# A decoder layer on eight cores: inputs laid out by partition, loads in two groups with a wait between, statistics by halves, power-of-two scales by integer arithmetic

## The chip, the cores and the metric

One Trainium2 chip, all eight cores. Each core runs the same program on its own two of the 16 batch elements; weights and constants are copied to every core, and no core talks to another. The metric is the device time in microseconds (us) of the slowest core. How the host lays out its arrays is not part of that time.

## The reference, cut to what matters

```python
# x: (16, 512, 256); ctx_1024: (16, 64, 256); all weights 256 x 256, all float32
x = x + attn(layernorm(x), Wq, bq, Wk, bk, Wv, bv)      # causal, one head of width 256
x = x + xattn(layernorm(x), ctx, ctx, ctx)              # gelu(x @ ctx.T) * (x @ ctx.T) @ ctx
x = x + ffn(layernorm(x), weight)                       # Hadamard, 4-bit rows, ternary weight
# attn:
q = x @ Wq.T + bq ; k = x @ Wk.T + bk ; v = x @ Wv.T + bv
att = softmax(where(causal, q @ k.T * 256**-0.5, -max)); out = att @ v
```

Both kernels use that q k^T is, up to terms that are constant along a row of the softmax, xn (Wq^T Wk) xn^T plus a bias: M = Wq^T Wk is computed once, on the chip, and keys are then the normalised input itself.

## The kernel before, in words

Each core has B = 2 batch elements of 512 rows, in NT = 4 tiles of 128 rows; the width C = 256 is KC = 2 blocks of 128. Every engine has its own list of calls, written out by hand at the end of its block; that list alone sets the engine's order, and semaphores join the engines. Products in nearly full precision are made from fp16 parts: a high part and the rest, `m_hi` and `m_lo`, `xT_hi` and `xT_lo`, and so on, so each product is three TensorE matmuls.

The part that the change touches is the start, up to the first product with M:

- SyncE (SP) issues fourteen loads one behind the other, none of which waits. `bq`, `wk`, `wq`, the two halves of x of batch 0 and `wvT` come first. Rows in DRAM are of 256 values, so a partition of a 128x512 tile is filled by two runs of 1 KB.
- TensorE runs 7 matmuls on zeros (`keep_warm`), then M into one PSUM bank (`combined_weights`), then `query_bias` (Wk^T bq), two sums over partitions with a matrix of ones (`weight_total`), 3 more matmuls on zeros, the 8 transposes of the normalised x (`input_transposes`), and then `query(0)`: 4 matmuls with `m_hi` and 4 with `m_lo` in turns on `xT_hi`, and 4 on `xT_lo`, all 128x512. Then come `ternary_sums`, `value(0)` and `scores(0)`.
- VectorE takes statistics of x by halves of two tiles (`input_stats`), but the variance of all four tiles at once; the largest value of each row of M (`rows_of_m`) stands between the two halves. `largest_m` and `largest_wv` feed the sums; `m_scales` masks the total to its exponent, takes a reciprocal and multiplies, which gives a power of two `wsc`. Then follow `input_shift`, two tiles of `normalise_input`, the scale of Wv and `m_low`.
- ScalarE normalises the tiles 2 and 3, makes `m_hi` (`m_high`), `xT_hi` (`input_hi`), then `wv_hi` and `wv_scaled`.
- GpSimd (POOL) computes the reciprocal root (`input_rstd`), `wv_lo`, and `xv` = x + bv.

Everything behind `query(0)` (attention of both batches, cross attention and quantised product in five units of tiles) keeps its order and its sizes. The names in rows: `st` statistics, `redm` row maxima of M, `redw` of the bias, `red_m`, `red_v` what the ones matrix sums, `pw` the masked total, `warm` the zeros, `bank` any PSUM bank, `idf` the identity for transposes.

## Time and profile before

| | before |
|---|---|
| device time, median of 3 runs | 78.64 us (78.33 to 78.83) |
| the profiled execution, its own time | 78.26 us |
| its span on the slowest core (core 0) | 76.5 us |
| spans of the eight cores | 73.8 to 76.5 us |
| busy on core 0: PE, DVE, ACT, POOL | 63.1, 58.1, 40.4, 26.7 us |

The profiled execution took 78.26 us, of which 1.76 us lie outside the span from the first to the last instruction. PE is TensorE's matmuls, PEld its weight loads, DVE is VectorE, ACT ScalarE, POOL GpSimd; SPq is SyncE's issue of DMAs. A start time counts from the span's start. A float32 matmul shows as two records, so four of them stand as x8. Shares of busy time are averages over stages with different limits; the chain of waits and the timeline of a stage tell which engine is last there.

### The profile page before, as it was taken

The page shows a single profiled execution, that of the slowest core. Times are in us where ns is not written, and L with a number is a line of the kernel's source. Part 1 is how long each engine was busy: PE and PEld are TensorE (multiplying, and loading weights), DVE is VectorE, ACT ScalarE, POOL GpSimd, SP SyncE. Part 2 cuts the span into 40 slices and gives each one's busy share as a digit, 9 for nine tenths or more (in the row PEclk, how much of TensorE's full clock was granted, in tenths as well). Part 3 has the DMA queues.
Part 4 walks back from the last instruction along what each step waited for, and adds up shares of the span by engine and source line. Part 5 has one row for each costly group of instructions (what it writes and reads, how often), then busy time and mean ns, then how long its engine had stood idle before and what let it go on. Part 6 is the DMA issues. An engine that isn't in the chain of part 4 may idle for free.

```text
span 76.5 us, 1185 instructions; the slowest of 8 cores (73.8 to 76.5 us)
## 1 busy us (share of the span) xinstructions
PE 63.1 (83%) x390; PEld 45.3 (59%) x390; DVE 58.1 (76%) x160; ACT 40.4 (53%) x86; POOL 26.7 (35%) x35
## 2 busy tenths in 40 slices
PE   3923996999999999999999999989999957186420
PEld 1303886383489765599859988958986834072100
DVE  3000339948779699899799899998999999989860
ACT  6000000568453989925569897682378745764500
POOL 2000005000895000003920033966917394269500
PEclk9999999999999999999999999999999999965555
DMA  0599989400000000000000000000000000300443
GB/s 0 95 231 233 247 239 278 124 29 0 0 0 9 0 0 0 0 0 4 0 4 9 0 0 0 0 0 0 0 0 0 0 9 4 133 0 0 137 148 126
DMA packets 4549, 3.93 MB, mean 51 GB/s; under 512 B 704, under 2 KB 4544, under 8 KB 4544
## 3 DMA queue, kind: packets, MB, share of 16 engines
q1 hardware_dynamic: 4544, 3.87, 18.6%
...
HBM read 2.82 MB, written 1.05 MB: 51 GB/s over the span
## 4 chain that ended last, share of the span: by engine, by line
PE 47%; DVE 31%; DMA 7%; ACT 6%; issue 4%; SPq 1%
PE bank L853 37%; DMA wq_sb<-in_wq 7%; DVE st L541 4%; PE bank L899 4%; DVE amax L745 3%; DVE x L719 3%; DVE sums L728 2%; PE bank L964 2%; DVE gated_h L713 2%; DVE rstd_q L743 2%; PE bank L860 2%; DVE qinv L752 2%; ACT L447 2%; DVE qs L747 2%; DVE st L589 1%
## 5 line engine op out<-in xcount | busy, mean ns | idle before, releaser
L302 POOL TENSOR_TENSOR rstd<-var,mhalf 128x2 f32<-128x2 f32 (+1 forms) x10 | 6.5, 655 | 23.9 <-DVE var L588 19.5
L541 DVE BATCH_NORM_STATS2 st<-x 128x6 f32<-128x512 f32 x10 | 6.9, 696 | 6.3 <-DMA x<-in_x 6.3
L385 ACT ACTIVATE xn<-x,shift,rstd 128x256 f32<-128x256 f32 x6 | 3.2, 590 | 12.2 <-DVE shift L568 12.2
L297 POOL TENSOR_TENSOR rstd<-var,mhalf 128x4 f32<-128x4 f32 x2 | 2.1, 1026 | 11.5 <-DVE var L557 11.4
L853 PE MATMUL bank<-had,uT 128*128 128x128 f32 x32 | 5.2, 304 | 0.9 <-ACT uT L452 0.9
L853 PE MATMUL bank<-wk_sb,wq_sb 128*128 128x256 f32 x8 | 3.8, 650 | 2.6 <-DMA wq_sb<-in_wq 2.6
L422 ACT ACTIVATE prob<-bank,ebias,exp_scale 128x128 f32<-128x128 f32 (+3 forms) x8 | 4.9, 619 | 1.5 <-DVE ebias L684 1.5
L860 PE MATMUL bank<-warm 128*128 128x512 bf16 x10 | 4.6, 627 | 1.2 <-DVE warm L545 1.2
L460 ACT ACTIVATE rounded<-bank,rnd,qinv 128x256 f32<-128x256 f32 x8 | 4.2, 565 | 2.5 <-DVE qinv L752 2.5
L853 PE MATMUL bank<-v_hi,pT_hi 128*128 128x256 f16 x20 | 5.5, 273 | 0.0
L853 PE MATMUL bank<-v_hi,pT_lo 128*128 128x256 f16 x20 | 5.5, 273 | 0.0
L853 PE MATMUL bank<-v_lo,pT_hi 128*128 128x256 f16 x20 | 5.5, 272 | 0.0
L853 PEld LDWEIGHTS bank<-had,uT 128*128 128x128 f32 x32 | 4.4, 207 | 1.8 <-issue 1.8
L318 POOL TENSOR_TENSOR sums<-x 128x256 f32<-128x256 f32 x6 | 4.3, 734 | 1.9 <-DVE x L719 1.9
L853 PEld LDWEIGHTS bank<-wk_sb,wq_sb 128*128 128x128 f32 x8 | 2.5, 330 | 4.0 <-issue 3.5
L310 POOL TENSOR_TENSOR xv<-x,bv_sb 128x1024 f32<-128x1024 f32 x2 | 4.7, 2348 | 0.0
L853 PE MATMUL bank<-xT_hi,q_hi 128*128 128x128 f16 (+3 forms) x16 | 4.7, 299 | 0.0
L853 PE MATMUL bank<-xT_lo,q_hi 128*128 128x128 f16 (+3 forms) x16 | 4.7, 299 | 0.0
L853 PE MATMUL bank<-xT_hi,q_lo 128*128 128x128 f16 (+3 forms) x16 | 4.7, 299 | 0.0
L414 ACT ACTIVATE v_hi<-bank 128x512 f16<-128x512 f32 x4 | 2.4, 597 | 4.2 <-PE bank L853 4.2
L853 PE MATMUL bank<-ctx_sb,gated_h 128*128 128x256 f32 x16 | 4.4, 388 | 0.2 <-DVE gated_h L713 0.2
L853 PE MATMUL bank<-ternT,qT 128*128 128x256 f16 x16 | 3.4, 340 | 1.3 <-ACT qT L466 1.3
...
## 6 DMA issues: line engine op xcount, KB each, us to landing
out_y<-yout SPq DMA_DIRECT2D x3, 256.0 KB, 2.2
x<-in_x SPq DMA_DIRECT2D x2, 256.0 KB, 7.3
...
wk_sb<-in_wk SPq DMA_DIRECT2D x1, 256.0 KB, 4.5
wq_sb<-in_wq SPq DMA_DIRECT2D x1, 256.0 KB, 5.2
wvT_sb<-in_wvT SPq DMA_DIRECT2D x1, 256.0 KB, 8.8
wfT_sb<-in_wffnT SPq DMA_DIRECT2D x1, 256.0 KB, 10.2
cT_sb<-in_ctxT SPq DMA_DIRECT2D x1, 256.0 KB, 8.8
```

Source lines behind the costliest of these rows:

```text
L302: nc.gpsimd.tensor_tensor(rstd[k][u][:], var[k][u][:], mhalf[:, 0:UNITS[u][2]], ALU.pow)\
L310: nc.gpsimd.tensor_tensor(xv[b][:], xb[b][:], bv_sb[:].unsqueeze(1).broadcast_to([P, NT, C]), ALU.add)\
L318: nc.gpsimd.tensor_tensor(sums[b][:, span(u), j, :], x3[b][:, span(u), 0:P], x3[b][:, span(u), P:2 * P], op).then_inc(sums_ready[u], 1)
L385: nc.scalar.activation(xn0[b][:, i, :], xb[b][:, i, :], ACT.Identity, bias=shift0[b][:, i:i + 1], scale=rstd0[b][:, i:i + 1]).then_inc(xn0 ...
L414: nc.scalar.activation(v_hi[b][:, 2 * j:2 * j + 2, :], bank(b, j)[:].rearrange("p (i c) -> p i c", i=2), ACT.Copy, scale=V_SCALE).then_inc ...
L422: nc.scalar.activation(prob[b][:, i, 0:w], score_bank(b, i)[:, 0:w], ACT.Exp, bias=ebias[b][:, i:i + 1], scale=exp_scale[:, 0:1], accum_ou ...
L460: nc.scalar.activation(rounded[u][:, j, :], place_a(u)[:, j * C:(j + 1) * C], ACT.Identity, bias=rnd[:, 0:1], scale=qinv[u][:, j:j + 1]).t ...
L541: return nc.vector.bn_stats(dst.rearrange("p i s -> p (i s)"), src[:, first:first + 2, :].rearrange("p i c -> p c i"))
L719: nc.vector.tensor_tensor(x3[b][:, span(u), :], place_a(u).rearrange("p (i c) -> p i c", i=n), x2[b][:, span(u), :], ALU.add).then_inc(x3_ ...
L853: ins = mm(out, a, b, start=(first and j == 0), stop=(last and j == len(pairs) - 1))
L860: mm(WF_BANK[:], warm[:, 0:P], warm[:], start=True, stop=True)
L899: ins = nc.tensor.transpose(bank(b, kc)[:, i * P:(i + 1) * P], xn0[b][:, i, kc * P:(kc + 1) * P], idf[:])
```

## The change

It does the following.

1. **Layout.** The host stores x, y and all weights so that what a partition needs lies in one piece: a load of a 128x512 tile has rows of 2 KB in place of two of 1 KB. Identity and `bq` are one array (`early`), and `bv`, the Hadamard signs, the fp16 identity and the mask are another (`late`).
2. **Loads.** SP issues `wk`, `wq` and the two halves of x of batch 0, waits until `wq` and both halves have landed, and only then issues `wvT`, x of batch 1 in halves, `late`, `wffnT`, `ctxT` and `ctx`. ScalarE's queue issues `early` ahead of its first work.
3. **Statistics.** Variance, reciprocal root and shift of batch 0 go by halves; ScalarE now takes tiles 0 and 1, VectorE 2 and 3. Each tile has its own semaphore, and its transposes wait for that one.
4. **Scale of M.** M's two blocks lie in two banks, each with its own row maxima, which the ones matrix sums unreduced, in three matmuls in place of one. The power of two comes from integer arithmetic on the exponent, without a reciprocal. `m_hi` moves from ScalarE to VectorE, in two blocks; `m_lo` is in two blocks.
5. **Scale of Wv.** It comes from the sum of squares, which ScalarE takes (`value_weights_norm`), in place of the maximum that VectorE took.
6. **TensorE's order.** 11 matmuls on zeros first and none later (7 and 3 before); `query` runs the four `m_hi` products, then the four `m_lo`, then `xT_lo`; `value(0)` stands ahead of `ternary_sums`.

SP's queue. Before:

```order
L259 DMA bq_sb<-in_bq 128x2
L260 DMA wk_sb<-in_wk 128x2x256
L261 DMA wq_sb<-in_wq 128x2x256
L264 DMA x<-in_x 128x2x256 x2
L265 DMA wvT_sb<-in_wvT 128x2x256
L266 DMA idf<-in_ident 128x128
L267 DMA x<-in_x 128x4x256
```

In the changed kernel, with what each waits for:

```order
L263 DMA wk_sb<-in_wk 128x512
L264 DMA wq_sb<-in_wq 128x512
L261 DMA x<-in_x 128x512 x2
L270 DMA wvT_sb<-in_wvT 128x512 [waits ld_x0_1,ld_x0_0,ld_wq]
L261 DMA x<-in_x 128x512 x2
```

`wvT` and all that stands behind it moved behind a wait for the first x.

TensorE, from the start to the first product with M. Before:

```order
L860 MATMUL bank<-warm 128x512 x7
L853 MATMUL bank<-wk_sb,wq_sb 128x256 x4
L853 MATMUL bank<-bq_sb,wk_sb 128x1 x4
L885 MATMUL bank<-red_m,ones 128x1
L885 MATMUL bank<-red_v,ones 128x1
L860 MATMUL bank<-warm 128x512 x3
L899 MATMUL bank<-idf,xn_0 128x128 x8
```

In the changed kernel, where `early_sb` is identity and `bq`, and `sqv` the sum of squares of Wv:

```order
L869 MATMUL bank<-warm 128x512 x11
L862 MATMUL bank<-wk_sb,wq_sb 128x256 x4
L862 MATMUL bank<-early_sb,wk_sb 128x1 x4
L916 MATMUL bank<-early_sb,xn_0 128x128 x2
L895 MATMUL bank<-redm,ones 128x1 x2
L897 MATMUL bank<-redw_min,ones 128x1
L916 MATMUL bank<-early_sb,xn_0 128x128 x6
L902 MATMUL bank<-sqv,ones 128x1
L862 MATMUL bank<-xT_hi,m_hi 128x512 x4
```

The sums of M moved between the first tile's transposes and the rest, the sum for Wv behind the transposes, and the three later matmuls on zeros are gone.

VectorE, from the second half of the statistics to M's scale. Before:

```order
L604 TENSOR_REDUCE redm<-bank 128x1
L541 BN_STATS st_0<-x 128x6
L557 TENSOR_SCALAR var_0<-st_0 128x4
L609 TENSOR_REDUCE redw<-bank 128x1
L610 SCALAR_TENSOR_TENSOR red_m<-redm,redw 128x1
L615 TENSOR_REDUCE redv<-wvT_sb 128x1
L616 TENSOR_SCALAR red_v<-redv 128x1
L620 TENSOR_SCALAR pw_m<-bank 128x1
L622 RECIPROCAL pinv_m<-pw_m 128x1
L627 TENSOR_SCALAR wsc_m<-pinv_m 128x1
```

In the changed kernel:

```order
L545 BN_STATS st_0<-x 128x6
L561 TENSOR_SCALAR var_0<-st_0 128x2
L609 TENSOR_REDUCE redm<-bank 128x1
L573 SCALAR_TENSOR_TENSOR shift_0<-st_0,rstd_0 128x2
L609 TENSOR_REDUCE redm<-bank 128x1
L567 TENSOR_SCALAR xn_0<-x,st_0,rstd_0 128x256
L615 TENSOR_REDUCE redw<-bank 128x1
L616 TENSOR_SCALAR redw_min<-redw 128x1
L567 TENSOR_SCALAR xn_0<-x,st_0,rstd_0 128x256
L621 TENSOR_SCALAR pw_m<-bank 128x1
L624 TENSOR_SCALAR wsc_m<-pw_m 128x1
L629 TENSOR_SCALAR m_hi<-bank,wsc_m 128x256 x2
```

The row maxima of M moved behind both halves' statistics, the normalisation ahead of M's scale, the maximum of Wv and a reciprocal are gone, and `m_hi` has come in from ScalarE.

The core of the diff:

```diff
+            sp.dma_start(wk_sb[:], wk).then_inc(ld_wk, 16)
+            sp.dma_start(wq_sb[:], wq).then_inc(ld_wq, 16)
+            x_half(0, 0)
+            x_half(0, 1)
+            sp.wait_ge(ld_wq, 16)
+            sp.wait_ge(ld_x[0][0], 16)
+            sp.wait_ge(ld_x[0][1], 16)
+            sp.dma_start(wvT_sb[:], wvT).then_inc(ld_wv, 16)
+            x_half(1, 0)
+            x_half(1, 1)
+            sp.dma_start(late_sb[:], late).then_inc(ld_late, 16)
+            sp.dma_start(wfT_sb[:], wffnT).then_inc(ld_wf, 16)
+            sp.dma_start(cT_sb[:].rearrange("p k b t f -> p (k b t f)"), ctxT).then_inc(ld_cT, 16)
+            sp.dma_start(ctx_sb[0:F], ctx_kv).then_inc(ld_ctx, 16)
...
+            def value_weights_norm():
+                act.wait_ge(ld_wv, 16)
+                nc.scalar.activation(wv_sq[:], wvT_sb[:], ACT.Square, scale=V_DOWN, accum_out=sqv[:, 0:1])\
+                    .then_inc(wv_norm, 1)
...
-            normalise_input(0, (2, 3))
-            m_high()
+            act.dma_start(early_sb[:], early).then_inc(ld_early, 16)
+            normalise_input(0, (0, 1), 1)
+            value_weights_norm()
             input_hi(0)
             value_weights_hi()
+            query_hi(0)
             weights_abs()
-            query_hi(0)
             value_hi(0)
...
+            def rows_of_m(kc):
+                dve.wait_ge(m_psum, kc + 1)
+                nc.vector.tensor_reduce(redm[:, kc:kc + 1], M_PART[kc], AX.X, ALU.max,
+                                        apply_absolute_value=True).then_inc(m_absmax, 1)
...
+            def largest_bias():
                 dve.wait_ge(w_psum, 1)
                 link(nc.vector.tensor_reduce(redw[:], W_BANK[:, 0:KC], AX.X, ALU.max, apply_absolute_value=True))
-                nc.vector.scalar_tensor_tensor(red[0][:], redm[:], G_MIN, redw[:], ALU.max, ALU.max)\
...
+            def m_scales():
+                dve.wait_ge(m_total, 1)
+                link(nc.vector.tensor_scalar(pw[0][:].bitcast(I32), TOTAL[0].bitcast(I32), EXPONENT, None,
                                              ALU.bitwise_and))
-                link(nc.vector.reciprocal(pinv[k][:], pw[k][:]))
-            def m_scales():
-                dve.wait_ge(m_total, 1)
-                power(0)
-                nc.vector.tensor_scalar(wsc[0][:], pinv[0][:], M_SCALE, None, ALU.mult).then_inc(m_scale_ready, 1)
-                nc.vector.tensor_scalar(exp_scale[:], pw[0][:], S_EXP, None, ALU.mult)
-                dve.wait_ge(m_scale_ready, 1)
+                link(nc.vector.tensor_scalar(wsc[0][:].bitcast(I32), pw[0][:].bitcast(I32), -1.0,
+                                             (254.0 + 7.0) * 2.0 ** 23, ALU.mult, ALU.add))
+            def m_high():
+                for kc in range(KC):
+                    nc.vector.tensor_scalar(m_hi[:, kc, :], M_PART[kc], wsc[0][:, 0:1], None, ALU.mult)\
+                        .then_inc(m_hi_ready, 1)
                 nc.vector.tensor_scalar(q_bias[:], W_BANK[:, 0:KC], wsc[0][:, 0:1], X_SCALE, ALU.mult, ALU.mult)\
                     .then_inc(q_bias_ready, 1)
+                nc.vector.tensor_scalar(exp_scale[:], pw[0][:], S_EXP, None, ALU.mult)
...
             def wv_scales():
                 dve.wait_ge(wv_total, 1)
+                link(nc.vector.tensor_scalar(norm_v[:], TOTAL[1], NORM_MIN, None, ALU.max))
+                link(nc.vector.tensor_scalar(pw[1][:].bitcast(I32), norm_v[:].bitcast(I32), 1, EXPONENT,
+                                             ALU.logical_shift_right, ALU.bitwise_and))
+                nc.vector.tensor_scalar(wsc[1][:].bitcast(I32), pw[1][:].bitcast(I32), -1.0, 195.0 * 2.0 ** 23,
+                                        ALU.mult, ALU.add).then_inc(wv_scale_ready, 1)
+                nc.vector.tensor_scalar(v_scale[:], pw[1][:], 2.0 ** 72 / (P_SCALE * V_KEPT), None, ALU.mult)
...
             warm_rows()
             zero_context()
-            input_stats(0, 0)
-            rows_of_m()
-            input_var(0)
-            largest_m()
-            largest_wv()
+            input_var(0, 0, slice(0, NH))
+            input_var(0, 1, slice(NH, NT))
+            rows_of_m(0)
+            input_shift(0, slice(0, NH), 1)
+            rows_of_m(1)
+            normalise_input(0, (2,), 2)
+            largest_bias()
+            normalise_input(0, (3,), 2)
             m_scales()
-            input_shift(0)
-            normalise_input(0, (0, 1))
+            m_high()
+            m_low()
             wv_scales()
-            m_low()
             input_lo(0)
             input_stats(1, 0)
-            input_var(1)
+            input_var(1, 1, slice(0, NT))
             query_lo(0)
...
+            def m_sum():
                 pe.wait_ge(consts_ready, 1)
-                pe.wait_ge((m_absmax, wv_absmax)[k], 1)
-                mm(TOTAL[k], ones[:], red[k][:], start=True, stop=True).then_inc((m_total, wv_total)[k], 1)
+                for kc in range(KC):
+                    pe.wait_ge(m_absmax, kc + 1)
+                    mm(TOTAL[0], ones[:], redm[:, kc:kc + 1], start=kc == 0, stop=False)
+                pe.wait_ge(w_absmax, 1)
+                mm(TOTAL[0], ones[:], redw_min[:], start=False, stop=True).then_inc(m_total, 1)
+            def wv_sum():
+                pe.wait_ge(wv_norm, 1)
+                mm(TOTAL[1], ones[:], sqv[:], start=True, stop=True).then_inc(wv_total, 1)
...
             def query(b):
                 pe.wait_ge(q_bias_ready, 1)
                 if b == 1:
                     pe.wait_ge(wsb_ready, 1)
+                for kc in range(KC):
+                    pe.wait_ge(xT_hi_ready, KC * b + kc + 1)
+                    pe.wait_ge(m_hi_ready, kc + 1)
+                    for mc in range(KC):
+                        products(bank(b, 2 + mc)[:], [(m_hi[:, kc, mc * P:(mc + 1) * P], xT_hi[b][:, kc, :])],
+                                 first=kc == 0, last=False)
+                for kc in range(KC):
+                    pe.wait_ge(m_ready, kc + 1)
+                    for mc in range(KC):
+                        products(bank(b, 2 + mc)[:], [(m_lo[:, kc, mc * P:(mc + 1) * P], xT_hi[b][:, kc, :])],
+                                 first=False, last=False)
...
-            keep_warm(7)
+            keep_warm(11)
             combined_weights()
             query_bias()
-            weight_total(0)
-            weight_total(1)
-            keep_warm(3)
-            input_transposes(0)
+            input_transposes(0, (0,))
+            m_sum()
+            input_transposes(0, (1, 2, 3))
+            wv_sum()
             query(0)
+            value(0)
             ternary_sums()
-            value(0)
             scores(0, (0, 1))
             scores(0, (2, 3))
-            input_transposes(1)
+            input_transposes(1, range(NT))
             prob_transposes(0, (0, 1))
```

## Rows read from the trace of the kernel before

**Rows 1.** TensorE's timeline on cores 0 and 6: start, time, what, count.

```profile
core 0 of [0, 1, 2, 3, 4, 5, 6, 7], span 76.5 us
17.36 0.58 PE L853 MATMUL bank<-xT_hi,m_hi 128*128 128x512 f16 x1
...
21.10 1.03 PE L853 MATMUL bank<-wf_abs,ones 128*128 128x256 f32 x4
...
core 6 of [0, 1, 2, 3, 4, 5, 6, 7], span 73.8 us
...
15.56 0.38 PE L853 MATMUL bank<-xT_hi,m_hi 128*128 128x512 f16 x1
...
18.33 1.03 PE L853 MATMUL bank<-wf_abs,ones 128*128 128x256 f32 x4
```

**Rows 2.** DMA issues of core 0: count, KB each, median us to landing.

```profile
x<-in_x SPq DMA_DIRECT2D x2, 256.0 KB, 7.3
...
wk_sb<-in_wk SPq DMA_DIRECT2D x1, 256.0 KB, 4.5
wq_sb<-in_wq SPq DMA_DIRECT2D x1, 256.0 KB, 5.2
wvT_sb<-in_wvT SPq DMA_DIRECT2D x1, 256.0 KB, 8.8
```

**Rows 3.** The same view of core 4.

```profile
x<-in_x SPq DMA_DIRECT2D x2, 256.0 KB, 6.1
...
wk_sb<-in_wk SPq DMA_DIRECT2D x1, 256.0 KB, 2.8
```

**Rows 4.** Page, GB/s in 40 slices of 1.91 us, core 0.

```profile
GB/s 0 95 231 233 247 239 278 124 29 0 0 0 9 0 0 0 0 0 4 0 4 9 0 0 0 0 0 0 0 0 0 0 9 4 133 0 0 137 148 126
```

**Rows 5.** SyncE's timeline on core 0: start, time, issue.

```profile
0.74 0.38 SPq L259 DMA_DIRECT2D bq_sb<-in_bq  x1
...
2.15 0.98 SPq L264 DMA_DIRECT2D x<-in_x  x2
```

**Rows 6.** VectorE's timeline on core 0.

```profile
11.36 0.69 DVE L541 BATCH_NORM_STATS2 st<-x 128x6 f32<-128x512 f32 x1
12.09 0.17 DVE L557 TENSOR_SCALAR var<-st 128x4 f32<-128x4 f32 x1
...
18.71 1.30 DVE L541 BATCH_NORM_STATS2 st<-x 128x6 f32<-128x512 f32 x2
...
26.80 0.42 DVE L648 TENSOR_SCALAR wsb<-bank 128x256 f32<-128x256 f32 x1
```

**Rows 7.** TensorE's timeline on core 0.

```profile
6.97 3.75 PE L853 MATMUL bank<-wk_sb,wq_sb 128*128 128x256 f32 x8 [2.61 <-DMA wq_sb<-in_wq]
...
10.51 1.71 PE L853 MATMUL bank<-bq_sb,wk_sb 128*128 128x1 f32 x8
...
12.77 0.56 PE L885 MATMUL bank<-red_m,ones 128*128 128x1 f32 x2 [0.55 <-DVE red_m L610]
...
15.50 1.94 PE L899 MATMUL bank<-idf,xn 128*128 128x128 f32 x8
...
18.59 0.63 PE L853 MATMUL bank<-xT_hi,m_lo 128*128 128x512 f16 x1
19.02 0.63 PE L853 MATMUL bank<-xT_hi,m_hi 128*128 128x512 f16 x1
```

**Rows 8.** TensorE's timeline on core 6.

```profile
6.87 1.97 PE L853 MATMUL bank<-wk_sb,wq_sb 128*128 128x256 f32 x8 [2.51 <-DMA wq_sb<-in_wq]
...
16.61 0.38 PE L853 MATMUL bank<-xT_hi,m_hi 128*128 128x512 f16 x1
16.82 0.38 PE L853 MATMUL bank<-xT_hi,m_lo 128*128 128x512 f16 x1
```

**Rows 9.** ScalarE's timeline on core 0.

```profile
16.62 0.60 ACT L379 ACTIVATE xT_hi<-bank 128x512 f16<-128x512 f32 x1 [0.69 <-PE bank L899]
...
17.97 0.71 ACT L396 ACTIVATE wv_hi<-wvT_sb,wsc_v 128x512 f16<-128x512 f32 x1
```

More of the change, by code:

```diff
@@ L42, with build @@
 UNITS = ((0, 0, 2), (0, 2, 2), (1, 0, 2), (1, 2, 1), (1, 3, 1))
-def build(nc, x, ctx_kv, ctxT, wq, bq, wk, wvT, bv, wffnT, hada, ident, ident16, mask, y):
-    B, T, C = x.shape
-    F = ctx_kv.shape[1]
-    NT = T // P
+def build(nc, x, ctx_kv, ctxT, wq, wk, wvT, wffnT, early, late, y):
+    B, _, NT, C = x.shape
+    T = NT * P
+    F = ctx_kv.shape[0]
     KC = C // P
@@ L86, in place_b @@
             return score_bank(b, first + 1)[:, 0:n * C] if n == 2 else score_bank(b, first)[:, C:2 * C]
-        M_BANK, W_BANK, WF_BANK = bank(1, 2), bank(0, 3), bank(1, 3)
-        TOTAL = [W_BANK[:, KC:KC + 1], bank(1, 0)[:, 0:1]]
+        W_BANK, WF_BANK = bank(0, 3), bank(1, 3)
+        M_PART = [bank(1, 1 + kc)[:, 0:C] for kc in range(KC)]
+        TOTAL = [bank(0, 2)[:, 0:1], bank(1, 0)[:, 0:1]]
         wq_sb = sb("wq_sb", [P, KC, C], F32)
@@ L909, in query @@
                     pe.wait_ge(wsb_ready, 1)
-                for mc in range(KC):
-                    cols = slice(mc * P, (mc + 1) * P)
-                    for kc in range(KC):
-                        pe.wait_ge(xT_hi_ready, KC * b + kc + 1)
-                        products(bank(b, 2 + mc)[:], [(m_hi[:, kc, cols], xT_hi[b][:, kc, :]),
-                                                      (m_lo[:, kc, cols], xT_hi[b][:, kc, :])], first=kc == 0, last=False)
+                for kc in range(KC):
+                    pe.wait_ge(xT_hi_ready, KC * b + kc + 1)
[3 more added lines that the diff above has]
+                                 first=kc == 0, last=False)
+                for kc in range(KC):
+                    pe.wait_ge(m_ready, kc + 1)
+                    for mc in range(KC):
+                        products(bank(b, 2 + mc)[:], [(m_lo[:, kc, mc * P:(mc + 1) * P], xT_hi[b][:, kc, :])],
+                                 first=False, last=False)
                 for mc in range(KC):
@@ L956, in scores @@
                     products(out[:, 0:w], pairs, last=False)
-                    mm(out[:, rows], idh[:], msk[:], start=False, stop=True).then_inc(scores_psum, 1)
+                    mm(out[:, rows], idh, msk, start=False, stop=True).then_inc(scores_psum, 1)
             def prob_transposes(b, tiles):
@@ L1037, in quant_transposes @@
                         ins = mm(place_b(u)[:, (kc * n + j) * P:(kc * n + j + 1) * P],
-                                 low[:, j, kc * P:(kc + 1) * P, 0], idh[:], start=True, stop=True)
+                                 low[:, j, kc * P:(kc + 1) * P, 0], idh, start=True, stop=True)
                 ins.then_inc(qT_psum, 1)
@@ L1123, with rows @@
     later = np.triu(np.ones((P, P)), 1) * MASKED
+    def rows(w):
+        return np.reshape(w, (-1, P, w.shape[-1])).transpose(1, 0, 2)
     shared = {
-        "wq": L0_attn_Wq, "bq": np.reshape(L0_attn_bq, (-1, P)).T, "wk": L0_attn_Wk, "wvT": np.transpose(L0_attn_Wv),
-        "bv": L0_attn_bv, "wffnT": np.transpose(L0_ffn_weight),
-        "hada": signs.astype(np.float32),
-        "ident": np.eye(P, dtype=np.float32),
-        "ident16": np.eye(P, dtype=np.float16),
-        "mask": later.astype(mybir.dt.np(BF16)),
+        "wq": rows(L0_attn_Wq), "wk": rows(L0_attn_Wk), "wvT": rows(np.transpose(L0_attn_Wv)),
+        "wffnT": rows(np.transpose(L0_ffn_weight)),
+        "early": np.concatenate([np.eye(P, dtype=np.float32), np.reshape(L0_attn_bq, (-1, P)).T], axis=1),
+        "late": np.concatenate([np.broadcast_to(L0_attn_bv, (P, C)), signs.astype(np.float32),
+                                np.eye(P, dtype=np.float16).view(np.float32),
+                                later.astype(mybir.dt.np(BF16)).view(np.float32)], axis=1),
     }
     per_core = x.shape[0] // N_CORES
+    NT = x.shape[1] // P
     maps = []
@@ L1144 @@
            for name, a in maps[0].items()}
-    aps["y"] = nc.dram_tensor("out_y", (per_core,) + tuple(x.shape[1:]), F32, kind="ExternalOutput").ap()
+    aps["y"] = nc.dram_tensor("out_y", (per_core, P, NT, C), F32, kind="ExternalOutput").ap()
     build(nc, **aps)
     r = run_bass_kernel_spmd(nc, maps, core_ids=list(range(N_CORES)))
-    return np.concatenate([r.results[core]["out_y"] for core in range(N_CORES)], axis=0)
+    return np.concatenate([r.results[core]["out_y"].transpose(0, 2, 1, 3).reshape((per_core,) + tuple(x.shape[1:]))
+                           for core in range(N_CORES)], axis=0)
```

175 lines of the change are left out of this document (73 added, 102 removed).

## Prediction

> **What bounds the kernel now.** First I read the spans of the cores, then TensorE's timeline on the slowest and the fastest, then the start on core 0 engine by engine.
>
> The end of `query(0)` sets everything behind it. I take the first record of `ternary_sums` as that end. It lies at 21.10 us on core 0 (span 76.5) and at 18.33 on core 6 (73.8) [rows 1]. From there to the end of the span it takes 55.40 and 55.47 us. So the slowest core is slow only because its start is, and each microsecond that the end of `query(0)` moves on the slowest core is one of the result, as long as the part behind it goes as now.
>
> The start on core 0 has three parts. **Loads:** the second half of x lands late. The two halves show a median of 7.3 us from issue to landing [rows 2]; the second is issued at about 2.65 [rows 5], and its statistics start at 11.36 [rows 6]. On core 4 the median is 6.1 [rows 3]. By 11.4 us the queue had moved (95 + 231 + 233 + 247 + 239) x 1.91 = 2.0 MB [rows 4], while `wk`, `wq` and this x are 1.05 MB: later loads travel beside earlier ones. **M:** four float32 matmuls from 6.97 to 10.7, then `query_bias` to 12.2 [rows 7]. **Chain:** variance, row maxima, sum, scale, `m_hi`, transposes, `xT_hi`, and the first product with M at 17.36 [rows 1].
>
> TensorE has two levels of clock, and matmuls of 512 columns show which: start to start 0.43 us at 1.2 GHz (core 0, 18.59 to 19.02 [rows 7]) and 0.21 at 2.4 GHz (core 6, 16.61 to 16.82 [rows 8]). M takes 3.75 us at the low and 1.97 at the high level. Core 0's query took 21.10 - 17.36 = 3.74 us, seven of its matmuls at the low level; core 6's took 2.77, all at the high one.
>
> **The change, part by part.** I count for the slowest core.
>
> *Loads.* `wk` takes the place of `bq`, 0.4 us earlier [rows 5]; `early` (67 KB) moves to ScalarE's queue and lands long before the transposes. Holding back the rest leaves 1.12 MB in flight. The second half of x then lands, at best, when that much had been moved: the fourth slice, 7.6 us, less 0.4, so 7.2 [rows 4]. At worst it lands as now, 11.35 - 0.4 = 10.9. I take core 4's median in place of core 0's: 2.65 + 6.1 - 0.4 = 8.3, since core 4 is the same queue with less in its way. For rows of 2 KB in place of 1 KB the trace has no row; from nothing to a third off each packet's time stays within these ends, and I take nothing. `wq` lands just ahead of M's first matmul, at 6.97 [rows 7], and then at about 6.3.
>
> *Zeros and M.* Eleven matmuls on zeros end at 1.2 + 11 x 0.43 = 5.9, seven at about 4.4. The pause before M is 0.4 us, not 2.61 [rows 7]. I take the high level for M: done at 6.4 + 2.0 = 8.4 in place of 10.7, `query_bias` at about 9.4. Its price, if that fails, is the first rival but one.
>
> *VectorE from x on.* Second half's statistics 0.70, variance 0.17, two row maxima at 0.42 each (128x256 from PSUM, as `wsb`), one tile normalised 0.42 (the same size), and shift and two short steps on the bias at 0.17 as the variance [rows 6]: 2.6 us, from 8.3 to 10.9. POOL's reciprocal root, now by halves, lies beside the row maxima. Gone from this chain: the maximum of Wv, one reciprocal, and a step back to ScalarE for `m_hi`. The first two sums of M are done by then; the third, 0.56 at the low level [rows 7], ends at 11.6 with its wait. Mask and subtraction 0.35, `m_hi` 0.84, `q_bias` 0.2 [rows 6]: 13.0. The other branch is longer: six of eight transposes behind the sum, 1.94 x 6/8 = 1.46 [rows 7], then `xT_hi` 0.60 [rows 9] and 0.1 of latency: 13.8. At the high level of the clock it would be 13.1.
>
> *The new wait.* SP waits for x, so `wvT` is issued at 8.4. Behind `wvT` hang, on ScalarE, the squares (0.71 as `wv_hi` [rows 9], and 0.2 for the accumulator) and behind these `input_hi`, which needs nothing of Wv; on TensorE `wv_sum` stands ahead of `query(0)`. The nearest row for its landing is `wk`, also the first large load of an idle queue with others behind it: 2.8 us on core 4 [rows 3], 4.5 on core 0 [rows 2]. I take 4.0, nearer to core 0, as the slowest core counts: 12.4. Then 0.91 + 0.60 + 0.1 puts the first product at 14.0, with ends of 12.8 and 14.5. This is as late as the branch above. What else is held back has slack: x of batch 1 was read from 18.71 us [rows 6] and everything else later; the 1.7 MB held back, at 1 MB in 4.2 us [rows 4], end by about 18, x of batch 1 by 14, and `weights_abs` now stands behind `query_hi`.
>
> The Trainium skill, page "DMA: Bandwidth & Descriptors", section "Rules for kernel authors", says to issue a load early and wait for it late, which speaks against this wait; by that rule alone the time would be that of the fourth rival.
>
> *Query.* Nothing keeps TensorE at work in the stretch ahead of it: the three matmuls on zeros are gone, and between M and the transposes little is left. On core 0 the level was low at the start of the query even with them. So I take the low level for the whole of it on the slowest core: 12 x 0.43 = 5.2 us in place of 3.74. The ends are 2.6 (all high) and, with `value(0)` at the low level too, 7.7 (24 matmuls of half the columns cost as much again). The order high, low, rest keeps `m_lo` (at 13.9) and `xT_lo` ahead of their use at the low level. `ternary_sums` and `value(0)` change places with the same sum; `wv_lo` on POOL (after `wv_hi` and its twin, near 17.8) is there before the value needs it.
>
> Of idle gaps the Trainium skill, page "TensorE: Matmul & The Clock Gate", section "Why this matters for your kernels", says that they throw the engine back to half its clock; core 0's slow first query matmuls [rows 7] agree. By the rule the query takes the 5.2 us that I take, by core 6's rows 2.8.
>
> *Sum.* End of `query(0)`: 14.0 + 5.2 = 19.2 against 21.1, so 1.9 us less. Span 76.5 - 1.9 = 74.6; with the 1.76 us outside the span, 76.4 against the execution's 78.26. The median of the runs, 78.64, is 0.4 higher, so I forecast 78.64 - 1.9 = **76.7 us**. Own range 76.0 to 77.5.
>
> **The rivals.**
>
> *More gain.* If x lands near the lower end and the clock rises within the query, the first product is at 13.0 and the query takes core 0's 3.74: end at 16.7, 4.4 us less, 74.2. With only the first of the two it is 18.2, 2.9 less, 75.7. For it: M's order and the packets; against it: the slowest of eight cores must have both. I place this case at 75.2. Chance 0.22.
>
> *The clock does not hold for M.* If the pause after the zeros leaves one core at the low level, M ends at 10.2, bias at 12.0, its maximum at 12.3, the sum at 12.9, the transposes at 14.5 and `xT_hi` at 15.2: end at 20.4, 0.7 less, 77.9. For it: core 0 ran all of M low though it worked without a pause. Chance 0.15.
>
> *The hold-back does nothing.* If x lands at 10.9 because the other cores' traffic is what delays it, the chain of 5.5 us gives 16.4, and `wvT`, issued at 11.0, gives 16.6; with the query at 3.7 to 5.2 the end is at 20.3 to 21.8: 77.8 to 79.3. Chance 0.10.
>
> *Slower.* `wvT` becomes what everything waits for. The case is slower by over 1% once its end of query passes 21.9, that is a first product past 16.7, that is a landing more than 6.7 us after issue. `wvT` took 8.8 on core 0 [rows 2], though with 1.05 MB ahead of it. At 7.5 us it gives 17.5 + 5.2 = 22.7, 1.6 more, 80.2. Against it is the empty queue. Chance 0.07.
>
> **How the numbers follow.** The forecast has 0.46. A measurement of this kernel can tell about 1% from no change, so faster is below 77.85: the forecast, the case of more gain, and a little of the others, 0.71; within 1% 0.21; slower 0.08. The range must leave out no more than 0.2: it runs from 74.8, into the case of more gain, to 78.6, which takes in the clock for M and half of the hold-back's; out of it are the slower case and the ends of two others.
>
> **What would show it.** Right: statistics of the second half near 8.4; M in 2.0 us on nearly all cores; `wv_sq` near 12.4 with ScalarE idle before it for `wvT`; the first product near 14 and at 0.43 spacing; from `value(0)` to the end the same 55.4 less the moved sums. Wrong would be: another stretch behind the query that grows, because an engine other than TensorE sets its pace; a clock that stays low into the scores; or x landing as late as before.

## The result and the profile after

The changed kernel takes a median of 75.87 us (74.98 to 76.44, 4 runs) against 78.58 us (78.33 to 78.83, 4 runs) of the kernel before on the same chip. By these medians it is 2.7 us less. The forecast was 76.7. The ratio is 0.957, with a 95% interval of 0.950 to 0.964; ratios and intervals here are of the means of the fast executions alone, those within 1.5% of their kernel's fastest (for the changed kernel 74.98 and 75.42), while the times in us are medians of all, so by the ratio the gain is 3.4 us. The profiled execution is the longest of the four, 76.44 us; its span is 74.3 us on core 3, and 2.14 us lie outside it (1.76 before). The other cores' spans are 71.6 to 72.8.

The page of the profile, core 3: bytes moved in the 40 slices, and DMA issues with their count, KB each and median us to landing. It answers to [rows 2 to 4].

```profile
GB/s 2 252 99 234 13 298 144 185 290 0 0 9 0 0 0 0 0 4 0 4 0 9 0 0 0 0 0 0 0 0 0 9 0 82 60 0 0 141 182 100
...
x<-in_x SPq DMA_DIRECT2D x4, 256.0 KB, 5.3
...
wk_sb<-in_wk SPq DMA_DIRECT2D x1, 256.0 KB, 3.4
wq_sb<-in_wq SPq DMA_DIRECT2D x1, 256.0 KB, 4.0
wvT_sb<-in_wvT SPq DMA_DIRECT2D x1, 256.0 KB, 3.7
```

The fifth slice, 7.4 to 9.3 us, is nearly empty (13 GB/s): the first group's bytes have been moved and the second group is only being issued. Before, the fifth slice moved 247 GB/s [rows 4]. The x4 are two loads of each batch, so 5.3 is a median over both groups.

Core 3's timeline from the loads to the scores, all engines: start, time, engine, line, what, count, and in brackets the idle time before it with what ended it. It answers to [rows 1] and [rows 5 to 9].

```profile
1.65 0.89 SPq L261 DMA_DIRECT2D x<-in_x  x2
...
5.55 1.89 PE L862 MATMUL bank<-wk_sb,wq_sb 128*128 128x256 f32 x8
...
7.46 0.70 DVE L545 BATCH_NORM_STATS2 st<-x 128x6 f32<-128x512 f32 x1 [5.68 <-DMA x<-in_x]
8.16 0.33 SPq L270 DMA_DIRECT2D wvT_sb<-in_wvT  x1
...
8.28 0.69 DVE L545 BATCH_NORM_STATS2 st<-x 128x6 f32<-128x512 f32 x1
...
9.60 1.09 ACT L388 ACTIVATE xn<-x,shift,rstd 128x256 f32<-128x256 f32 x2 [7.14 <-DVE shift L573]
...
10.34 0.41 PE L916 MATMUL bank<-early_sb,xn 128*128 128x128 f32 x2 [2.12 <-ACT xn L388]
...
10.57 0.40 DVE L567 TENSOR_SCALAR xn<-x,st,rstd 128x256 f32<-128x256 f32 x1
...
10.96 0.36 PE L897 MATMUL bank<-redw_min,ones 128*128 128x1 f32 x2
...
11.18 0.85 PE L916 MATMUL bank<-early_sb,xn 128*128 128x128 f32 x6
...
11.86 0.63 ACT L394 ACTIVATE wv_sq<-wvT_sb 128x512 f32<-128x512 f32 x1 [1.17 <-DMA wvT_sb<-in_wvT]
...
12.49 1.06 ACT L382 ACTIVATE xT_hi<-bank 128x512 f16<-128x512 f32 x2
...
13.16 1.87 PE L862 MATMUL bank<-xT_hi,m_hi 128*128 128x512 f16 x4
...
14.82 1.91 PE L862 MATMUL bank<-xT_hi,m_lo 128*128 128x512 f16 x4
...
16.53 1.91 PE L862 MATMUL bank<-xT_lo,m_hi 128*128 128x512 f16 x4
...
18.24 0.42 PE L862 MATMUL bank<-wv_hi,xT_hi 128*128 128x256 f16 x1
...
21.18 1.03 PE L862 MATMUL bank<-wf_abs,ones 128*128 128x256 f32 x4
22.04 0.22 PE L862 MATMUL bank<-xT_hi,q_hi 128*128 128x128 f16 x1
```

Read it from below. The query ends at 18.24, where the value begins; before it ended at 21.10 on core 0 [rows 1]. Its four products with `m_lo` and its four with `xT_lo` take 1.91 us each, at the low clock. The first product waits for `xT_hi`, that for `wv_sq` ahead of it on ScalarE, and that for `wvT`: ScalarE stood idle for 1.17 us. That holds for three cores (3, 6 and 7); on the other five, as on core 0 below, the profile puts the end of TensorE's wait down to `q_bias` on VectorE. M took 1.89 us directly behind the zeros.

The same timeline of core 0, the one that finished first (span 71.6), TensorE only:

```profile
9.87 0.41 PE L916 MATMUL bank<-early_sb,xn 128*128 128x128 f32 x2 [1.16 <-ACT xn L388]
...
12.32 1.04 PE L862 MATMUL bank<-xT_hi,m_hi 128*128 128x512 f16 x4 [0.57 <-DVE q_bias L631]
13.19 1.03 PE L862 MATMUL bank<-xT_hi,m_lo 128*128 128x512 f16 x4
...
15.51 0.27 PE L862 MATMUL bank<-wv_hi,xT_hi 128*128 128x256 f16 x1
```

Here the query takes 3.19 us, all at the high clock, against core 3's 5.08. The pause ahead of the transposes was 1.16 us in place of 2.12, but that alone doesn't tell: core 5 had 1.42 and took 3.20 us for the query, core 7 had 1.36 and took 4.27. Of the 2.73 us between the two ends of the query 0.84 come from its start and 1.89 from the clock. By core the query took 3.2 to 5.1 us in this execution. The runs spread over 1.5 us; where the query ran at the high clock on all cores they spread over 0.4 (`e3` below).

### The profile page after: what moved, and what is told of

It is laid out like the page before. It is cut to its first block, busy times and chain, and to the rows that moved or that the text cites. A ratio compares the mean times of both kernels' runs of the same rounds, so it can differ in the third digit from the quotient of the medians.

```text
span 74.3 us, 1199 instructions; the slowest of 8 cores (71.6 to 74.3 us)
## 1 busy us (share of the span) xinstructions
PE 60.5 (81%) x395; PEld 43.2 (58%) x395; DVE 57.2 (77%) x162; ACT 40.7 (55%) x87; POOL 27.1 (36%) x36
## 4 chain that ended last, share of the span: by engine, by line
PE 42%; DVE 33%; DMA 8%; ACT 7%; issue 5%; SPq 1%
PE bank L862 36%; DMA x<-in_x 8%; DVE st L545 5%; DVE amax L752 3%; DVE x L726 3%; DVE sums L735 2%; DVE gated_h L720 2%; PE bank L986 2%; DVE rstd_q L750 2%; DVE qinv L759 2%; ACT L450 2%; DVE qs L754 2%; PE bank L916 2%; DVE st L594 1%; ACT qT L469 1%
## 5 line engine op out<-in xcount | busy, mean ns | idle before, releaser
L304 POOL TENSOR_TENSOR rstd<-var,mhalf 128x2 f32<-128x2 f32 (+1 forms) x10 | 6.5, 655 | 25.6 <-DVE var L593 21.2
L862 PE MATMUL bank<-late_sb,uT 128*128 128x128 f32 x32 | 4.7, 284 | 0.9 <-ACT uT L455 0.9
L298 POOL TENSOR_TENSOR rstd<-var,mhalf 128x2 f32<-128x2 f32 (+1 forms) x3 | 2.4, 809 | 7.6 <-DVE var L561 7.5
L862 PEld LDWEIGHTS bank<-late_sb,uT 128*128 128x128 f32 x32 | 4.0, 191 | 1.8 <-issue 1.8
L312 POOL TENSOR_TENSOR xv<-x,late_sb 128x1024 f32<-128x1024 f32 x2 | 4.7, 2350 | 0.0
L673 DVE SCALAR_TENSOR_TENSOR q_lo<-bank,q_bias,q_hi 128x512 f16<-128x512 f32 x4 | 2.9, 749 | 2.3 <-ACT q_hi L411 2.2
L1037 PE MATMUL bank<-early_sb,sums 128*128 128x128 f32 x16 | 2.7, 283 | 2.1 <-DVE sums L735 2.0
L862 PE MATMUL bank<-uT,cT_sb 128*128 128x256 f32 (+1 forms) x20 | 4.3, 339 | 0.0
L455 ACT ACTIVATE uT<-bank 128x512 f32<-128x512 f32 (+1 forms) x5 | 2.6, 511 | 3.2 <-PE bank L1037 3.2
```

Source lines behind the costliest of these rows:

```text
L304: nc.gpsimd.tensor_tensor(rstd[k][u][:], var[k][u][:], mhalf[:, 0:UNITS[u][2]], ALU.pow)\
L312: nc.gpsimd.tensor_tensor(xv[b][:], xb[b][:], bv_sb.unsqueeze(1).broadcast_to([P, NT, C]), ALU.add)\
L455: nc.scalar.activation(uT2[u][:], place_b(u).rearrange("p (k t) -> p k t", k=KC), ACT.Copy)\
L673: nc.vector.scalar_tensor_tensor(q_lo[b][:, mc, :], bank(b, 2 + mc)[:], q_bias[:, mc:mc + 1], q_hi[b][:, mc, :], ALU.add, ALU.subtract).th ...
L862: ins = mm(out, a, b, start=(first and j == 0), stop=(last and j == len(pairs) - 1))
L1037: ins = nc.tensor.transpose(place_b(u)[:, (kc * n + j) * P:(kc * n + j + 1) * P], sums[b][:, i, kc, :], idf)
```

## The experiments

Twelve kernels ran, in three groups on one chip each, every group with its own runs of the kernel before: `e1` to `e4`, `e5` to `e8`, `e9` to `e12`. The changed kernel itself gave 0.957 (0.950 to 0.964) at first and 0.969 (0.965 to 0.973) when it was run again, which is 0.9 us apart, so between groups a difference below 1 us isn't read.

**The changed kernel again** (`e11`), no edit.

> The changed kernel again, unchanged, beside the other three on the same chip. Both theories expect 75.2 to 76.4 us; it is the measure for the differences of the others, and its cores show how much the number of slow matmuls in the query varies from one execution to the next.

Measured: 76.20 us (76.08 to 76.41) against 78.53. Core by core the query took from 3.1 to 4.9 us. Below, "the changed kernel" is 75.87 to 76.20.

### The loads

**No wait on SP** (`e1`).

```diff
-            sp.wait_ge(ld_wq, 16)
-            sp.wait_ge(ld_x[0][0], 16)
-            sp.wait_ge(ld_x[0][1], 16)
```

> The changed kernel without SyncE's three waits, so that wvT and all later loads are issued at once. Theory (later loads slow the first ones): the second half of x lands at 9 to 11 us on the slow cores in place of 8.2 at the latest, and the first product with M starts 1 to 2 us later there; time 76.5 to 77.5 us. Rival (a load issued early costs nothing, and x lands early because of its 2 KB rows): x by 8.3 us, wvT by 10, ScalarE no longer waits for wvT, time 75.2 to 76 us, as the changed kernel or 0.3 to 0.7 less.

Measured: 76.83 us (76.64 to 77.12), ratio 0.977 (0.971 to 0.982). The theory held. I put the wait at some 1.1 us, an estimate from `e2` and `e4`, which have the wait, differ from the changed kernel in another point each, and ran in the same group (75.67 and 75.79); by their ratios it is 1.0 to 1.4. Over the eight cores the second half's statistics start at 8.3 to 9.5 us in place of 7.6 to 8.3, the first product at 12.8 to 15.2 in place of 12.3 to 13.2. Core 1 shows how a late load is followed by a slow clock, first in the view of DMA issues (median us to landing), then in its timeline.

```profile
x<-in_x SPq DMA_DIRECT2D x4, 256.0 KB, 7.5
...
wvT_sb<-in_wvT SPq DMA_DIRECT2D x1, 256.0 KB, 7.5
```

```profile
9.47 0.70 DVE L542 BATCH_NORM_STATS2 st<-x 128x6 f32<-128x512 f32 x1 [2.60 <-DMA x<-in_x]
...
11.54 0.66 PE L913 MATMUL bank<-early_sb,xn 128*128 128x128 f32 x2 [3.34 <-ACT xn L385]
...
13.13 1.52 PE L913 MATMUL bank<-early_sb,xn 128*128 128x128 f32 x6
```

The second half's statistics start 1.2 us later than on core 3 above, TensorE stood still for 3.34 us, and its six transposes then took 1.52 us instead of 0.85. The first product came at 15.18. The Trainium skill, page "DMA: Bandwidth & Descriptors", section "Rules for kernel authors", says to issue a load early and wait late; here the measurement decides otherwise, as the early issue of all later loads cost 1.1 us by the estimate above, and x, ahead of them in the same queue, landed later.

**`wvT` ahead of the wait** (`e7`): only its issue moves up, behind x.

```diff
+            sp.dma_start(wvT_sb[:], wvT).then_inc(ld_wv, 16)
             sp.wait_ge(ld_wq, 16)
             sp.wait_ge(ld_x[0][0], 16)
             sp.wait_ge(ld_x[0][1], 16)
-            sp.dma_start(wvT_sb[:], wvT).then_inc(ld_wv, 16)
```

> The changed kernel with wvT issued ahead of the waits, so that only the loads behind it are held. Theory (with the query at the low clock, the wait for wvT is what is last on the slowest core): wvT lands by 9.5 us, ScalarE no longer waits for it, the second half of x lands 0 to 0.5 us later, and the time is 75.3 to 75.8 us, 0 to 0.5 less than the changed kernel. Rival (256 KB beside x delay x by as much as they are early): x at 9 us on the slowest core, time 76 to 76.6 us.

Measured: 76.32 us (76.14 to 76.55), ratio 0.972 (0.968 to 0.977): the theory's 75.3 to 75.8 was missed, the rival's 76 to 76.6 held. From the changed kernel it can't be told apart. `wv_sq` starts at 10.4 to 11.5 us in place of 10.5 to 11.9, but the second half's statistics at 8.1 to 9.1 in place of 7.6 to 8.3. ScalarE no longer waits for `wvT`, but it has the normalised tiles ahead of the squares, and these come later with x.

**Rows of 1 KB** (`e2`): x and the four weight matrices lie in DRAM as before and are rearranged in the load. One of its lines:

```diff
-            sp.dma_start(wk_sb[:], wk).then_inc(ld_wk, 16)
+            sp.dma_start(wk_sb[:], wk.rearrange("(k p) c -> p k c", p=P)).then_inc(ld_wk, 16)
```

> The changed kernel with x and the four weight matrices laid out in DRAM as before, so that their loads have runs of 1 KB again; the waits stay. Theory (the rows gain nothing, which the prediction took): x and wq land as in the changed kernel within 0.3 us, time within 0.4 us of it. Rival (the number of packets sets the pace of the queue): the first 1.1 MB take 1 us longer, the second half of x lands near 9.2 us in place of 8.2, and the time is 0.8 to 1.2 us longer.

Measured: 75.67 us (74.98 to 76.69), ratio 0.959 (0.948 to 0.969), as the changed kernel. The second half's statistics start at 7.3 to 8.2 us, in place of 7.6 to 8.3. The layout is worth nothing that shows.

**The wait in the kernel before** (`e5`).

```diff
+            sp.wait_ge(ld_wq, 16)
+            sp.wait_ge(ld_x0[0], 16)
+            sp.wait_ge(ld_x0[1], 16)
             sp.dma_start(wvT_sb[:], wvT).then_inc(ld_wv, 16)
```

> The kernel before, with the one addition that SyncE waits for wq and both halves of the first x before it issues wvT and what follows. Theory (holding the later loads back is a gain by itself, because the slow cores wait for x): the second half of x lands by 8.7 us in place of 11.4 on the slowest core, and the first product with M starts up to 1.5 us earlier there; time 77 to 78 us. Rival (in the old order wvT and the identity, which come behind the wait, are then last: VectorE reads wvT ahead of M's scale): wvT at 11.8 or later on some core stalls VectorE and the time is 78.3 to 79.5 us, no gain.

Measured: 78.36 us against 78.56, ratio 0.997 (0.993 to 1.001): nothing, and outside the theory's 77 to 78. By SP's issue of `wvT` x had landed at 8.1 to 8.7 us on every core, yet the statistics start at 9.5 to 11.2. The timeline of this kernel's core 0 shows what stands ahead of them:

```profile
8.33 0.37 SPq L268 DMA_DIRECT2D wvT_sb<-in_wvT  x1
...
10.45 0.69 DVE L607 TENSOR_REDUCE redm<-bank 128x1 f32<-128x512 f32 x1 [2.17 <-PE bank L856]
11.05 0.69 DVE L544 BATCH_NORM_STATS2 st<-x 128x6 f32<-128x512 f32 x1
```

The kernel before, core 0, has the same picture without the wait:

```profile
10.76 0.69 DVE L604 TENSOR_REDUCE redm<-bank 128x1 f32<-128x512 f32 x1 [2.02 <-PE bank L853]
```

The row maxima of M wait for TensorE, and the statistics follow directly. So the 11.36 of [rows 6] had two causes that ended together. Of the two halves of x on core 0 of the kernel before, the view of their line says:

```profile
DMA to landing us min/median/max: 5.9/7.3/8.7
```

The second, issued at 2.65, landed 8.7 us later, at 11.3: as late as the prediction read it. But VectorE was at the row maxima until then as well, and the wait took away only one of the two. On the other seven cores x had landed at 8.6 to 10.5, and the statistics started at 9.5 to 11.6.

### M's clock

**Seven zeros in the changed kernel** (`e4`).

```diff
-            keep_warm(11)
+            keep_warm(7)
```

> The changed kernel with 7 matmuls on zeros at the start in place of 11. Theory (the four more hold the clock up through M): on the slow cores M takes up to 3.75 us in place of 1.97 and the first product starts about 1 us later, time 0.5 to 1.3 us longer. Rival (M is not last: VectorE's chain behind x is): time within 0.3 us of the changed kernel, although M is slower on some cores.

Measured: 75.79 us (75.71 to 76.29), ratio 0.965 (0.958 to 0.971). M took 2.98 to 3.75 us on four cores and 1.97 on the other four, and the result is that of the changed kernel: the rival held. On core 3, with M at 3.75 us, the two row maxima are split around the chain:

```profile
6.36 3.75 PE L862 MATMUL bank<-wk_sb,wq_sb 128*128 128x256 f32 x8 [2.00 <-DMA wq_sb<-in_wq]
...
7.74 0.69 DVE L545 BATCH_NORM_STATS2 st<-x 128x6 f32<-128x512 f32 x1
...
10.15 0.42 DVE L609 TENSOR_REDUCE redm<-bank 128x1 f32<-128x256 f32 x1 [1.12 <-PE bank L862]
...
13.26 1.28 PE L862 MATMUL bank<-xT_hi,m_hi 128*128 128x512 f16 x3 [0.64 <-DVE q_bias L631]
```

VectorE waits 1.12 us for M's second block, but the statistics have long been done, and the bias products took 1.03 us in place of 1.71 [rows 7]. The first product, 13.26, is 0.10 later than on core 3 of the changed kernel. The three cores with M at 3.6 to 3.75 have no pause ahead of the transposes and started the first product at 12.4 to 13.3, those with M at 1.97 at 11.8 to 12.5. But the three took 4.3 us for the query, the others 4.0 to 5.1, so the query ended at 16.7 to 17.6 on the three and at 16.0 to 17.6 on the others. What a slow M costs ahead of the query came back in it; that the missing pause is the reason is not shown.

**Eleven zeros in the kernel before** (`e6`).

```diff
-            keep_warm(7)
+            keep_warm(11)
```

> The kernel before with 11 matmuls on zeros ahead of M in place of 7. Theory (M at the low clock was part of the slowest core's start): M takes 1.97 us on nearly all cores and the first product starts up to 0.8 us earlier where x is not last; time 77.6 to 78.3 us. Rival (x and VectorE's chain are last, as the run with 7 zeros in the changed kernel showed): within 0.4 us of the kernel before.

Measured: 77.80 us (77.57 to 77.85), ratio 0.991 (0.988 to 0.995): 0.7 us less. M took 1.96 or 1.97 us on seven cores. On the slowest core, 6, the first product came at 15.69 in place of 17.36 on core 0 before, but the query took 4.55 us in place of 3.74: half of the earlier start went to the clock. In the old order M's clock counts, in the new one it doesn't.

**Both, in the kernel before** (`e9`): the three waits of `e5` and the eleven zeros of `e6`.

> The kernel before with both edits together: SP waits for wk, wq and the first x before it issues the rest, and eleven matmuls on zeros stand ahead of M in place of seven. Alone the first gave 0.997 and the second 0.991 of the time before. Theory of two covers (in the old order VectorE's row maxima of M stand ahead of the second half's statistics, so x landing early is hidden behind a slow M, and a fast M is hidden behind a late x): together they give more than their sum, the second half's statistics start at about 8.5 to 9.0 us on all cores and the time is 76.8 to 77.3 us. Rival (the eleven zeros bring all there is to have in the old order, and the hold-back nothing): 77.8 us as with the zeros alone.

Measured: 77.83 us (77.51 to 78.02), ratio 0.990 (0.986 to 0.994), as with the zeros alone. My theory of two covers fails: the statistics did start at 8.9 to 9.5 us, but the first product came at 15.5 to 17.0. Core 1:

```profile
9.46 0.69 DVE L544 BATCH_NORM_STATS2 st<-x 128x6 f32<-128x512 f32 x1
...
12.21 0.69 DVE L618 TENSOR_REDUCE redv<-wvT_sb 128x1 f32<-128x512 f32 x1 [1.60 <-DMA wvT_sb<-in_wvT]
...
13.77 0.73 DVE L565 TENSOR_SCALAR xn<-x,st,rstd 128x256 f32<-128x256 f32 x2
```

The maximum of Wv stands on VectorE ahead of the normalisation. With `wvT` held back, VectorE waits 1.60 us there, and everything queued behind it waits too. The changed kernel takes that number from ScalarE, behind the normalised tiles. So in the old order the wait on SP only moves the place at which VectorE waits. That the moved statistic of Wv is what makes it pay is argued from these rows; no run moves that statistic alone.

### The order on VectorE and ScalarE

**Second half's statistics late, seven zeros** (`e10`).

```diff
-            input_var(0, 1, slice(NH, NT))
-            rows_of_m(0)
             input_shift(0, slice(0, NH), 1)
+            rows_of_m(0)
             rows_of_m(1)
+            input_var(0, 1, slice(NH, NT))
```

> The changed kernel with seven matmuls on zeros in place of eleven, and on VectorE both row maxima of M ahead of the statistics of x's second half, as in the old order. Theory of two covers: M's clock is the gate again. On cores whose M takes 3.75 us the statistics start near 9.3 to 9.7 in place of 7.5 to 8.3, the first product is 0.7 to 1.5 us later there, and the time is 76.3 to 77.3 us, against 75.79 us with seven zeros in the changed order. Rival (M's clock costs nothing in this kernel, whatever VectorE's order, since wvT comes last anyway): 75.5 to 76.0 us.

Measured: 77.67 us (76.91 to 77.72), ratio 0.985 (0.979 to 0.992), 1.9 us more than `e4` and 1.5 more than `e11` of the same group. The median lies above the theory's range, and M's clock is not the reason: on the slowest core, 0, M ended at 7.1 us, ahead of all VectorE's work, and the three cores with M at 2.8 to 3.0 us have spans of 73.2 to 74.7, the others 72.7 to 75.6. On core 3, M took 1.96 us and was long done:

```profile
8.21 0.16 DVE L573 SCALAR_TENSOR_TENSOR shift<-st,rstd 128x2 f32<-128x2 f32 x1 [0.90 <-POOL rstd L298]
8.29 0.75 DVE L609 TENSOR_REDUCE redm<-bank 128x1 f32<-128x256 f32 x2
...
8.95 0.69 DVE L545 BATCH_NORM_STATS2 st<-x 128x6 f32<-128x512 f32 x1
```

The edit also moved the statistics behind `shift`, which waits 0.90 us for POOL's reciprocal root. The run shows what VectorE's order is worth (1.5 to 1.9 us); how much of it is `shift` and how much the row maxima is not separated.

**`m_hi` on ScalarE again** (`e12`).

```diff
-                    nc.vector.tensor_scalar(m_hi[:, kc, :], M_PART[kc], wsc[0][:, 0:1], None, ALU.mult)\
+                    nc.scalar.activation(m_hi[:, kc, :], M_PART[kc], ACT.Copy,
+                                         scale=wsc[0][:, 0:1]).then_inc(m_hi_ready, 1)
```

> The changed kernel with m_hi made on ScalarE again, in two steps behind the normalised tiles (0, 1) and ahead of the squares of Wv, in place of VectorE. Theory (the first product waits for wvT by way of the squares and input_hi, which stand behind m_hi on ScalarE; m_hi takes about 0.9 us there and a handover 0.1): the squares start when m_hi is done, near 12.6 to 12.8 on the slowest core in place of 11.9, and the time is 0.4 to 0.9 us longer, 76.3 to 76.8 us. Rival (VectorE, with m_lo and q_bias behind m_hi, is what the query waits for, and is relieved): the same time or up to 0.3 us less.

Measured: 77.02 us (76.39 to 78.09), ratio 0.973 (0.968 to 0.978), against 76.20 and 0.969 (0.965 to 0.973) of `e11` in the same group. The medians are 0.8 us apart, the ratios only 0.3 us, and the intervals overlap: no price is shown. What changed on ScalarE is in the rows of core 4:

```profile
8.04 0.33 SPq L270 DMA_DIRECT2D wvT_sb<-in_wvT  x1
...
11.61 0.84 ACT L394 ACTIVATE m_hi<-bank,wsc_m 128x256 f16<-128x256 f32 x2 [1.05 <-DVE wsc_m L631]
...
12.34 0.63 ACT L400 ACTIVATE wv_sq<-wvT_sb 128x512 f32<-128x512 f32 x1
```

The squares no longer wait for `wvT`, but for `m_hi` ahead of them: `wv_sq` starts 4.1 to 4.9 us after `wvT`'s issue on the eight cores, with the changed kernel 2.5 to 3.7.

### The clock of the query

**Zeros in the pauses** (`e3`): eight matmuls on zeros behind the bias, two behind the transposes.

```diff
             query_bias()
+            keep_warm(8)
             input_transposes(0, (0,))
             m_sum()
             input_transposes(0, (1, 2, 3))
+            keep_warm(2)
             wv_sum()
```

> The changed kernel with 8 matmuls on zeros behind the query bias and 2 ahead of the sum for Wv, where TensorE stands idle for 2.1 and 0.6 us. Theory (what is left in the slowest core is the low clock in the query, 5.1 us where the high one takes 2.8): most cores run the whole query high, the slowest span falls by 1 to 2 us and the spread between runs falls too; time 74 to 75 us. Rival (the chain on VectorE and the landing of wvT set the pace anyway, or the clock falls all the same): within 0.4 us of the changed kernel, or up to 0.5 longer where the zeros run at the low level and hold the transposes back.

Measured: 74.46 us (74.14 to 74.58), ratio 0.946 (0.940 to 0.951): 1.4 to 1.7 us less than the changed kernel, 1.2 to 1.3 less than `e2` and `e4` of the same group. Core 3:

```profile
8.52 1.89 PE L869 MATMUL bank<-warm 128*128 128x512 bf16 x8
...
12.67 1.04 PE L862 MATMUL bank<-xT_hi,m_hi 128*128 128x512 f16 x4 [0.18 <-DVE q_bias L631]
13.54 1.03 PE L862 MATMUL bank<-xT_hi,m_lo 128*128 128x512 f16 x4
...
15.87 0.27 PE L862 MATMUL bank<-wv_hi,xT_hi 128*128 128x256 f16 x1
```

On this core the first product came at 12.67, and the query then took 3.20 us. On no core did it take more, and the spans are 71.8 to 72.5. The zeros are not free. From the second half's statistics to the first transposes it takes 2.1 us on every core of the changed kernel, here 2.1 to 3.6: on six cores the transposes stand behind zeros that are not yet done. On core 2 ScalarE then waits for them:

```profile
8.16 1.09 ACT L388 ACTIVATE xn<-x,shift,rstd 128x256 f32<-128x256 f32 x2 [5.72 <-DVE shift L573]
...
8.68 1.89 PE L869 MATMUL bank<-warm 128*128 128x512 bf16 x8
...
10.41 0.38 PE L916 MATMUL bank<-early_sb,xn 128*128 128x128 f32 x2
...
11.99 1.09 ACT L382 ACTIVATE xT_hi<-bank 128x512 f16<-128x512 f32 x2 [1.89 <-PE bank L916]
```

The high clock in the query gives back more than that.

**Fewer zeros, and the bias maximum ahead of the last but one normalisation** (`e8`).

```diff
-            normalise_input(0, (2,), 2)
             largest_bias()
+            normalise_input(0, (2,), 2)
...
+            keep_warm(6)
             input_transposes(0, (0,))
```

> The changed kernel with zeros where TensorE stands idle (6 behind the query bias, 2 ahead of the sum for Wv) and the maximum of the bias ahead of the third tile's normalisation on VectorE. Theory (two gains add: the query at the high clock, worth 1.4 us in the run with 8 zeros, and 0.4 us off the chain to M's scale on cores that do not wait for wvT): 73.9 to 74.4 us. Rival (wvT is last on the slowest core once the clock is high, so the reordering gains nothing, or six zeros don't hold the clock): 74.4 to 75.5 us.

Measured: 74.48 us (73.98 to 74.63), ratio 0.949 (0.944 to 0.953), as `e3`: the rival held. Six zeros do what eight did, and hold the transposes back on three cores, by 0.4 to 0.6 us. The move of the maximum adds nothing that shows; the two edits were not tried apart.

## Why the prediction came out as it did

The direction and the chain on the slowest core were right. The size was 0.8 us short (75.87 for 76.7, just below the own range's 76.0): two terms of the sum were mis-sized, the first product (0.84 us too late) and the part behind the query (0.66 too short), and the price of a late x in the old order was wrong.

- **The slowest core is slow by its start: right.** After, the spans differ by 2.7 us, the stretch from `ternary_sums` to the end by 0.3 (53.1 to 53.4).
- **x: the landing right, what it holds up before only half seen.** Its second half was there at 8.16, for 8.3, and the 11.36 of [rows 6] was indeed its landing on core 0. But M's row maxima held VectorE as long: `e5`, with x there at 8.3, still has the statistics at 11.05. So a late x was not by itself what made the old start late. The wait is worth 1.1 us (`e1`) in the new order and nothing in the old.
- **2 KB rows at nothing: right** (`e2`).
- **M at the high clock: right, and of no weight here.** M ended at 7.4, for 8.4, as it began when the zeros ended. The rival with M at the low clock was priced at 77.9; `e4` ran four cores so and took 75.79. That rival kept the low clock for all that follows M: bias products at 1.8 us, a sum at 0.6, transposes at 1.6 and a query at 5.2. They took 1.03, 0.36 and 0.85 us, and the query 4.29 on core 3, since the clock had risen right behind M.
- **VectorE from x to the last normalised tile: right.** 2.69 us (8.28 to 10.97), for 2.6.
- **The new wait: right in kind, too long.** `wvT` landed 3.7 us after issue, for 4.0, and issue was at 8.16, for 8.4: together 0.54. The squares held `xT_hi` for 0.63 us, not 0.91, since reading the accumulator lies beside it: 0.28. Hence 13.16 for 14.0. The branch by the transposes was ready 0.5 us before (0.85 us for six, and the last sum 0.36, both at the high clock).
- **The query at the low clock: right for the core that counts.** 5.08 us for 5.2. On the other cores it took 3.2 to 4.3, and `e3`, with the pauses filled, has it at 3.2 us or less on all cores, for 1.2 to 1.7 us of the time. Which of the pauses decides was not found: the one ahead of the transposes doesn't order the cores. The rows of before that the prediction named for it say less than it took from them: ahead of core 0's query TensorE had paused for 0.55 us at most since M's start, and six of its matmuls, not seven, start 0.35 us or more apart. The Trainium skill, page "TensorE: Matmul & The Clock Gate", section "Why this matters for your kernels", warns of idle gaps between bursts of matmuls; `e3` agrees in direction, but cores with pauses of 1.36 and 1.42 us took 4.27 and 3.20, which a gap's length does not explain.
- **The part behind it: 0.66 us longer than taken.** From 18.24 to the end are 56.06 us, for 55.40. The value's first matmuls at the low clock take 0.32 of it (3.80 us from the query's end to the scores, for 3.48 before). The other 0.34 lies behind the scores: 52.26 us from there to the end, against 51.92 on core 0 before. The cores of the kernel before differ by as much (core 4 has 52.43), so it has no cause of its own that shows.
- **The sum.** The end of the query came 0.96 us early and the rest 0.66 late, so the profiled span, 74.3, was near the 74.6 of the sum by errors that cancel. That the median lies 0.6 below the profiled execution, where before it lay 0.4 above, was not foreseen; probably it is the clock again, as this execution had a core with the whole query slow.

The gain is 2.7 us by the first medians and 2.4 to 3.4 by its two ratios. The kernel before could have had 0.7 of it by zeros alone (`e6`) and nothing by the wait alone or beside them (`e5`, `e9`). The changed kernel without its wait has 1.8 (`e1`, by its ratio of 0.977), zeros included. What is left for the rest of the change, about 1 us without the wait and about 2 with it, is an estimate from these differences. I put it down to the new order on VectorE and ScalarE: statistics of x ahead of M's maxima, Wv's number off VectorE. How it divides among the moved statistics, the statistic of Wv, the split sums and the integer scale was not separated; `e10` says that VectorE's order alone can cost 1.5 to 1.9 us.
